# A mixture of experts sorted by pairs of experts in place of single experts

**Profile.** One profiled execution on the slowest core, in us unless ns is written; L12 is line 12 of the kernel. 1 busy time (PEld: TensorE's weight loads), 2 busy tenths in 40 slices (PEclk: granted clock), 3 DMA queues, 4 the chain that ended last, 5 costly groups with the idle time before them and its releaser, 6 DMA issues. The chain is left out here.

```text
span 808.7 us, 16943 instructions
## 1 busy us (share of the span) xinstructions
PE 778.0 (96%) x5859; PEld 662.0 (82%) x5859; DVE 418.6 (52%) x1265; ACT 453.3 (56%) x1475; POOL 281.9 (35%) x302
## 2 busy tenths in 40 slices
PE   7899999999999999999999999999899977999996
PEld 6788888888888888888888888888667867999885
DVE  5646455464646646453533545355758642333457
ACT  4766556565655767665656656556734433454221
POOL 1554225223412545452253235225201770000573
PEclk9999999999999999999999999999999997999999
DMA  7796000000000102000000000200050456664343
GB/s 217 277 426 214 2 0 0 0 0 0 0 0 1 54 26 80 1 6 22 0 0 26 0 0 9 95 1 27 2 201 32 183 194 199 208 204 150 97 131 105
DMA packets 33607, 64.53 MB, mean 80 GB/s; under 512 B 3412, under 2 KB 15060, under 8 KB 32980
## 3 DMA queue, kind: packets, MB, share of 16 engines
q1 hardware_dynamic: 29460, 51.27, 19.0%
q0 software_dynamic: 4096, 12.59, 4.6%
HBM read 38.02 MB, written 30.02 MB: 84 GB/s over the span
## 5 line engine op out<-in xcount | busy, mean ns | idle before, releaser
L438 POOL TENSOR_TENSOR prob<-prob,rsum 128x512 f32<-128x512 f32 x128 | 133.1, 1040 | 353.2 <-DVE rsum L650 353.2
L531 ACT ACTIVATE prob<-psS,nmin 128x128 f32<-128x128 f32 x512 | 180.7, 367 | 50.8 <-PE psT L782 41.4
L629 DVE CUSTOM_DVE_ANT_0 psS<-psS,mask 128x128 f32<-128x128 f32 x256 | 66.3, 320 | 79.9 <-PE psS L771 79.9
L531 ACT ACTIVATION_READ_ACCUMULATOR prob<-psS,nmin 128x1 f32 x512 | 105.1, 205 | 0.0
L632 DVE TENSOR_REDUCE nmin<-psS 128x4 f32<-128x512 f32 x64 | 43.8, 685 | 82.9 <-PE psS L771 82.6
L782 PE MATMUL psT<-ident,prob 128*128 128x128 f32 x512 | 80.3, 279 | 2.7 <-DVE oT_lo L612 2.7
L142 PE MATMUL psA<-wo_lo,oT_hi 128*128 128x256 f32 x256 | 77.1, 301 | 0.0
L509 ACT ACTIVATE v<-psW 128x512 f32<-128x512 f32 x64 | 38.2, 597 | 67.7 <-PE psW L144 67.7
L771 PE MATMUL psS<-kt,q 64*128 64x128 f32 x1024 | 74.4, 285 | 1.9 <-ACT prob L531 1.9
L782 PEld LDWEIGHTS psT<-ident,prob 128*128 128x128 f32 x512 | 58.5, 140 | 19.8 <-issue 3.4
L771 PEld LDWEIGHTS psS<-kt,q 64*128 64x128 f32 x1024 | 62.1, 187 | 13.3 <-issue 13.3
(11 more groups left out here) (284 smaller groups left out, 1935.6 us busy)
## 6 DMA issues: line engine op xcount, KB each, us to landing
hs<-above SPq DMA_DIRECT2D x1, 9984.0 KB, 30.1
stage<-hs SPq DMA_DIRECT2D x39, 256.0 KB, 2.8
ys<-z SPq DMA_DIRECT2D x39, 128.0 KB, 1.8
w_lo<-w_raw SPq DMA_DIRECT2D x4, 1024.0 KB, 7.9
stage<-ctxT SPq DMA_DIRECT2D x4, 512.0 KB, 4.1
out<-xres SPq DMA_DIRECT2D x16, 128.0 KB
xres<-x SPq DMA_DIRECT2D x3, 512.0 KB, 8.6
stage<-wq SPq DMA_DIRECT2D x2, 512.0 KB, 4.8
```

What stands on the lines that cost most here:

```text
L438: nc.gpsimd.tensor_tensor(prob[:, r, :], prob[:, r, :], rsum[:, r].unsqueeze(2).broadcast_to([P, TPG, P]), ALU.mult).then_inc(prob_done, 1)
L531: e = nc.scalar.activation(prob[:, n, :], flat(psS[:])[:, n * P:(n + 1) * P], ACT.Exp, bias=nmin[:, n:n + 1], scale=-1.0, accum_out=psums[ ...
L629: m = nc.vector.tensor_tensor_reduce(sc, sc, mask[:], 1.0, LARGE, ALU.add, ALU.min, nmin[:, i * TPG + n:i * TPG + n + 1])
```

**Old kernel.**

| what | value |
|---|---|
| median of 3 runs | 812.97 us (810.18 to 815.25) |
| the profiled execution | 810.43 us, its span 808.7 us |
| TensorE (PE) busy | 778.0 us, 96% of the span |
| VectorE (DVE) busy | 418.6 us, 52% |
| ScalarE (ACT) busy | 453.3 us, 56% |
| GpSimd (POOL) busy | 281.9 us, 35% |
| POOL line L1025 (scatters) in the chain that ended last | 4% of the span |
| loads `stage<-hs` | 39 of 256 KB each |
| stores `ys<-z` | 39 of 128 KB each |
| gathers `stage<-ys,slot` | 32, mean 1055 ns on POOL |

**Reference program.**

```python
def _swiglu(x):
    a, b = jnp.split(x, 2, axis=-1)
    return jax.nn.silu(a) * b
shared = _swiglu(flat @ w_in.T) @ w_out.T
g_probs = jax.nn.softmax(flat @ wg.T + gb, axis=-1)
g_idx = jnp.argmax(g_probs, axis=-1)
e_logits = flat @ we.T + eb
egid = jnp.arange(NUM_EXPERTS) // EXPERTS_PER_GP
masked = jnp.where(g_idx[:, None] == egid[None, :], e_logits, -jnp.inf)
...
topv, topi = jax.lax.top_k(p_expert, TOP_K)
w_se = jnp.zeros((S, NUM_EXPERTS), x.dtype).at[jnp.arange(S)[:, None], topi].add(topv)
h = _swiglu(flat @ w1.T)                    # 2048 x 512
for e in range(NUM_EXPERTS):
    routed = routed + h * w_se[:, e:e + 1] @ w2[e].T
return (shared + routed).reshape(Bs, Ts, C)
```

**Modification.** A token's two experts are taken as one of 12 sets (two groups, six pairs in each), and tokens are sorted by set. Every token has one slot, so there are 16 scatters and 16 gathers. The slots of a set are padded to tiles of 128, which makes 27 tiles; each passes through two experts (24 matmuls) into the two halves of a row of `ys`, now 512 wide. VectorE works out the set of each token in two rounds (`expert_pairs`), the counts have 12 columns in place of 8, and the expert of a tile is found through a table of steps. The additions at the end are ordered anew: the shared part of the last group is added last, half by half.

```diff
-NT = (CHOICES * B * S + NE * (P - 1)) // P
+PAIR_SETS = [(g * PER_GROUP + a, g * PER_GROUP + b)
+             for g in range(GROUPS) for a in range(PER_GROUP) for b in range(a + 1, PER_GROUP)]
+NC = len(PAIR_SETS)
+NT = (B * S + NC * (P - 1)) // P
...
-        ys = nc.dram_tensor("ys", [SLOTS, D], F32, kind="Internal").ap()
+        ys = nc.dram_tensor("ys", [SLOTS, CHOICES * D], F32, kind="Internal").ap()
...
+                    if j == LN_AT:
+                        nc.gpsimd.iota(expert_ids[:], pattern=[[1, NE]], base=0, channel_multiplier=0,
+                                       allow_small_or_imprecise_dtypes=True).then_inc(ffn_consts, 1)
+                        for n, pair in enumerate(PAIR_SETS):
+                            nc.gpsimd.memset(codes[:, n:n + 1], float(pair[0] * NE + pair[1])).then_inc(ffn_consts, 1)
+                            for c in range(CHOICES):
+                                nc.gpsimd.memset(next_expert[:, c, n:n + 1],
+                                                 float(PAIR_SETS[min(n + 1, NC - 1)][c] - pair[c])).then_inc(ffn_consts, 1)
...
-            Y_BANKS = [psT[:, 0, 0:D], psT[:, 1, 0:D], psW[:, 1, 0:D]]
+            Y_BANKS = [psT[:, 0, :], psT[:, 1, :], psW[:, 1, :]]
...
-                return z[:, i % BUFS, :]
+                return (flat(z[:, 0:2, :]), flat(z[:, 2:4, :]), above[:])[i % BUFS]
 
             def yg(n):
-                return chunk(LOADS + n % YGS // 2)[:, (n % 2) * D:(n % 2 + 1) * D]
+                return chunk(n % YGS)
...
-                sp.wait_ge(scattered, B * CHOICES * 16)
+                sp.wait_ge(scattered, B * 16)
...
-                        sp.wait_ge(shared_added, 2 * NGRP)
+                        sp.wait_ge(shared_added, 2 * (NGRP - 1) + T % TPG // 2 + 1)
...
-                    for c in range(CHOICES):
-                        d = nc.gpsimd.indirect_dma_start(
-                            hs[:, :], bass.IndirectOffsetOnAxis(ap=slot[:, c, T:T + 1], axis=0), h_slot(T), None,
-                            bounds_check=SLOTS - 1, oob_is_err=False)
-                        d.then_inc(scattered, 16)
+                    nc.gpsimd.indirect_dma_start(
+                        hs[:, :], bass.IndirectOffsetOnAxis(ap=slot[:, T:T + 1], axis=0), h_slot(T), None,
+                        bounds_check=SLOTS - 1, oob_is_err=False).then_inc(scattered, 16)
...
-                for n in range(B * CHOICES):
+                for n, T in enumerate(OUT_ORDER):
                     if n >= YGS:
-                        pool.wait_ge(added, n - YGS + 1)
-                    T, c = OUT_ORDER[n // CHOICES], n % CHOICES
+                        pool.wait_ge(added, CHOICES * (n - YGS + 1))
                     nc.gpsimd.indirect_dma_start(
-                        yg(n), None, ys[:, :], bass.IndirectOffsetOnAxis(ap=slot[:, c, T:T + 1], axis=0),
+                        yg(n), None, ys[:, :], bass.IndirectOffsetOnAxis(ap=slot[:, T:T + 1], axis=0),
                         bounds_check=SLOTS - 1, oob_is_err=False).then_inc(yg_in[n % YGS], 16)
...
-                def unselected():
-
-                    dve.wait_ge(sel_done, 2)
-                    nc.vector.tensor_scalar(unsel[:], sel[:].bitcast(F32), -BIG, BIG, ALU.mult,
-                                            ALU.add).then_inc(unsel_done, 1)
-                    nc.vector.tensor_tensor(wse[:], wse[:], sel[:].bitcast(F32), ALU.mult).then_inc(unsel_done, 1)
+                def expert_pairs(r):
+
+                    tiles = slice(ROUND[r][0], ROUND[r][-1] + 1)
+                    n = len(ROUND[r])
+                    link, linked = chain(pair_step, r * PSTEPS)
+                    ids = expert_ids[:].unsqueeze(1).broadcast_to([P, n, NE])
+                    low_, high_ = low[:, 0:n, :], high[:, 0:n, :]
+                    dve.wait_ge(sel_done, r + 1)
+                    link(nc.vector.tensor_scalar(unsel[:, tiles, :], sel[:, tiles, :], -BIG, BIG, ALU.mult, ALU.add))
+                    link(nc.vector.tensor_tensor(wse[:, tiles, :], wse[:, tiles, :], sel[:, tiles, :], ALU.mult))
+                    linked()
+                    link(nc.vector.tensor_tensor(low_, ids, unsel[:, tiles, :], ALU.add))
+                    link(nc.vector.tensor_tensor(high_, ids, unsel[:, tiles, :], ALU.subtract))
+                    linked()
+                    link(nc.vector.tensor_reduce(chosen_id[:, 0, tiles], low_, AX.X, ALU.min))
+                    link(nc.vector.tensor_reduce(chosen_id[:, 1, tiles], high_, AX.X, ALU.max))
+                    linked()
+                    link(nc.vector.scalar_tensor_tensor(code[:, tiles], chosen_id[:, 0, tiles], float(NE),
+                                                        chosen_id[:, 1, tiles], ALU.mult, ALU.add))
+                    linked()
+                    nc.vector.tensor_tensor(pairs[:, tiles, :], wide(code[:, tiles], NC),
+                                            codes[:].unsqueeze(1).broadcast_to([P, n, NC]),
+                                            ALU.is_equal).then_inc(pairs_done, 1)
...
-                    link(nc.vector.tensor_tensor(low, pos, unsel[:], ALU.add))
-                    link(nc.vector.tensor_tensor(high, pos, unsel[:], ALU.subtract))
-                    linked()
-                    link(nc.vector.tensor_reduce(chosen_pos[:, 0, :], low, AX.X, ALU.min))
-                    link(nc.vector.tensor_reduce(chosen_pos[:, 1, :], high, AX.X, ALU.max))
-                    linked()
-                    nc.vector.tensor_copy(slot[:], chosen_pos[:]).then_inc(slots_known, 1)
+                    link(nc.vector.tensor_tensor(own, pos, pairs[:].bitcast(F32), ALU.mult))
+                    linked()
+                    link(nc.vector.tensor_reduce(slot_of[:], own, AX.X, ALU.add))
+                    linked()
+                    nc.vector.tensor_copy(slot[:], slot_of[:]).then_inc(slots_known, 1)
 
...
+                    link, linked = chain(slot_step, 8)
+                    linked()
+                    link(nc.vector.tensor_tensor(passed, ends[0:1, :].unsqueeze(1).broadcast_to([1, NT, NC]),
+                                                 wide(slot_ids[:], NC), ALU.is_le))
+                    linked()
+                    for c in range(CHOICES):
+                        link(nc.vector.tensor_tensor(steps_to[c], passed, next_expert[:, c, :].unsqueeze(1).broadcast_to(
+                            [1, NT, NC]), ALU.mult))
+                    linked()
+                    for c in range(CHOICES):
+                        link(nc.vector.tensor_reduce(expert_of[:, c, :], steps_to[c], AX.X, ALU.add))
+                    linked()
+                    for c in range(CHOICES):
+                        link(nc.vector.tensor_scalar(expert_of[:, c, :], expert_of[:, c, :], float(PAIR_SETS[0][c]), float(D),
+                                                     ALU.add, ALU.mult))
...
                 def add_shared(g):
                     n = S_ORDER.index(g)
-                    dve.wait_ge(shared_mm, n + 1)
                     if n == NGRP - 1:
                         dve.wait_ge(added, AHEAD * CHOICES)
                     for i in range(2):
+                        dve.wait_ge(shared_mm, 2 * n + i + 1)
                         half = flat(xres[:, g * TPG + 2 * i:g * TPG + 2 * i + 2, :])
                         nc.vector.tensor_tensor(half, psA[:, i, :], half, ALU.add).then_inc(shared_added, 1)
 
                 def add_routed(i):
                     T = OUT_ORDER[i]
-                    if i < B - TPG or i >= AHEAD:
+                    if i < B - TPG:
                         dve.wait_ge(shared_added, 2 * (i // TPG + 1))
+                    dve.wait_ge(yg_in[i % YGS], 16 * (i // YGS + 1))
                     for c in range(CHOICES):
-                        n = i * CHOICES + c
-                        dve.wait_ge(yg_in[n % YGS], 16 * (n // YGS + 1))
                         if c:
-                            dve.wait_ge(added, n)
-                        nc.vector.scalar_tensor_tensor(xres[:, T, :], yg(n), weight[:, c, T:T + 1], xres[:, T, :],
+                            dve.wait_ge(added, i * CHOICES + c)
+                        nc.vector.scalar_tensor_tensor(xres[:, T, :], yg(i)[:, c * D:(c + 1) * D], weight[:, c, T:T + 1], xres[:, T, :],
                                                        ALU.mult, ALU.add).then_inc(added, 1)
 
                 residual(dve, L0 - 1, 1)
...
                 gate_maxima(0)
                 gate_ranks(0, between=3)
+                expert_pairs(0)
                 logits_copy(1)
                 dve.wait_ge(gate_copied, 2)
                 gate_maxima(1)
                 unit(4)
                 gate_ranks(1)
-                unselected()
+                expert_pairs(1)
                 unit(5)
                 slots()
                 unit(6)
...
-                for name, n in (("S01", 0), ("S02", 1), ("S03", 1), ("S10", 1), ("S11", 1), ("S12", 1), ("S13", 1), ("S20", 1), ("S21", 2), ("S22", 1),
```

(120 more changed lines are left out.)

**Forecast.** TensorE was taken to bound the feed-forward part almost everywhere. The terms -9 + 14.5 + 3 - 2 gave +6.5 us on 812.97; taking a little less, it predicted 818.5 us, 8 times in 10 between 811 and 827 us.

**Outcome.** The kernel now needs 1.1% more time.

The changed kernel takes 822.38 us (median of 10 runs, 819.93 to 824.85), the kernel before took 812.99 us beside it (10 runs, 810.18 to 815.6). The ratio is 1.0113, 95% interval 1.0096 to 1.0131: slower by 1.1%, 9.4 us. The profiled execution took 822.76 us, its span is 821.0 us.

The account below looks back on a forecast made before the run.

Parts of the forecast that it names:

- The hole ahead of the loop: TensorE's 10.3 us wait for the first slot tiles behind 32 scatters goes, apart from about 1 us: minus 9 us.
- The loop: Loop over tiles: 27 at 3.37 us, 91.0 us, against 75.3 plus about 1 us for lower clock: plus 14.5 us.
- VectorE's chain ahead of the loop: Before the loop: two expert_pairs rounds of about 2 us, half reaching TensorE, and slot_experts another 1 us: plus 3 us.
- The end: At the kernel's end: the last two tiles' additions no longer follow the shared part; four go: minus 2 us.
- The 1 us taken off the sum: On the summed +6.5 us: a little less is taken, as fixed waits in the tiles may shrink with their number.
- The strongest way to the other side: Ahead of and in the loop: VectorE's new chains fit its idle time, tiles cost only 3.2 us; kernel ends at 807 us.

**Why the prediction was near, and which of its terms was too small.**

The measured outcome is 9.4 us slower (ratio 1.0113), against 5.5 us forecast (818.5 us) with a range of 811 to 827 us. The time lies in the range, but the outcome held likeliest, within 1% either way (0.59), is not what came; slower by over 1% had 0.35, and the interval of the ratio reaches down to that 1%. The main cause: sorted by pairs, every tile of 128 tokens goes through two experts, so that 27 tiles are 54 products where 39 tiles were 39. The loop over the tiles is bound by TensorE and grew from 76.07 to 95.86 us, 19.8 us, which is more than the 11 us that the earlier end of the scatters gave back. That the loop sets the time was shown from both sides: with 24 tiles in place of 27 the changed kernel took 812.77 us, level with the kernel before (ratio 0.9996, 0.9979 to 1.0013), and with the second product left out of every tile it took 781.61 us.

- *The hole ahead of the loop, forecast as 9 us gained and 1 us of lower clock besides.* Right. TensorE had waited 10.3 us for the first tile behind 32 scatters; with the scatters of the second choices left out of the kernel before, which leaves 16, the time fell from 813.65 to 802.47 us, 11.2 us, and TensorE waited 0.68 us there. The clock's 1 us stood at the loop's start (3.21 us from the first transposes to the first matmul, 2.18 with 16 scatters) and not in the loop itself (76.07 and 76.85 us).
- *The loop, forecast as 3.37 us a tile, 91.0 us in place of 75.3, and put at 14.5 us more with the 1 us of clock taken off.* This term was too small: 3.550 us a tile, 95.86 us, 19.8 us more than before. The forecast added twelve matmuls of 0.12 us to the old tile and left out that a second expert needs a second load of its column offset into a register of TensorE's sequencer. With one load a tile for both products (both then take the first expert's columns) a tile took 3.275 us and the kernel 814.81 us, 7.6 us less than with two. So of the loop's 19.8 us the second load is 7.4 and the larger number of matmuls 12.4. Moved behind the first twelve matmuls the second load cost as much as ahead of them (822.03 us, 3.551 us a tile): it isn't hidden by what stands before it in the tile.
- *VectorE's chain ahead of the loop, forecast as 3 us.* The mechanism was right, the size was too small: 5.5 us in the profiled execution (71.56 us from the end of attention to the loop's first transposes, against 66.08 where only the scatters were halved). The step that failed is that half of each extra round on VectorE would be taken up by the two buffers of h, so that 1 us a round reaches TensorE. The first round took 1.8 us, near the 2 assumed, but TensorE waited 2.01 us for a unit of h behind it and 1.67 us for the second round, and reached the counting matmuls, which give the slots, 3.2 us later, not 2. In the run that only moved the second register load to a later place in the tile, with nothing changed ahead of the loop, the granted clock stayed at 1.00 and the stretch took 70.46 us: 4.4 us are the chain's own. In the changed kernel's own trace TensorE's clock was at its lower level, 1.2 GHz, for about 7 us behind the two waits, and that made up the other 1.1 us; the forecast had no term for it. With the counts two units later the stretch was 2.3 us shorter in the trace at the same clock, but the times (822.69 us) don't show a gain; how much of the 4.4 us could be had is open.
- *The end, forecast as 2 us gained because four additions no longer follow the shared part.* Right by the traces: from the first unit behind the loop to the end it is 55.60 us where it was 57.64, and the four additions had taken 2.06 us. No run undid this part alone.
- *The 1 us taken off the sum*, because fixed waits in the tiles might shrink with their number: with one register load a tile took 3.275 us, 0.1 under the 3.37 forecast, so something did shrink; the second load outweighed it.
- *The strongest way to the other side*, VectorE's chains in its idle time and 3.2 us a tile, would have needed both; neither held.

That the total came within 3.9 us owes something to luck: the hole gave back 1.2 us more than was forecast with its clock, which offset part of what the loop and VectorE's chain cost beyond their terms.

The sum of the stages between the two profiled executions is 11.8 us, between the medians 9.4: the kernels' runs scatter by about 5 us each, and one execution of each is not their median.

The Trainium skill bears on two of these. "TensorE: Matmul & The Clock Gate", section "Wait — 56ns, not 53.3ns?", gives 426.7 ns from start to start for 512 columns at 1.2 GHz and 215.7 ns at 2.4 GHz. The trace agrees at the lower clock (0.43 us) and is slower at the upper one, 0.23 us. "Runtime: NRT & Kernel Launch", section "Instruction fetch mechanics", puts a register load at about 200 ns, of loads from HBM in what the runtime adds around a kernel. Here the offset came from the on-chip memory, and a second load in a tile cost 275 ns of TensorE's time, of the same order; no run here times the load itself.

**What to carry to other kernels.**

Sorting by a set of experts halves the rows that are moved, but each padded tile is then paid once for every expert in the set: count products (tiles x experts), with the padding of the worst case, before counting DMAs. A gain at a wait is bounded by that wait, here 10.3 us and the clock behind it, however much work is removed from the engine that caused it. And when an inner loop of TensorE is nearly without gaps, each further value that its sequencer has to load into a register is a term of the sum, at 0.28 us here more than two matmuls of 256 columns.

**What the runs showed of the hardware that was not expected.**

- The price of a register load in TensorE's stream depends on how much stands between loads. With one load to 24 matmuls and 4 transposes it is not to be seen (3.275 us a tile, weight loads 65.00 of 65 us busy); with one to 12 and 4 a tile took 1.986 us, though a product of 12 matmuls at 0.119 us less than the 3.275 would be 1.85, so 0.14 us is over (about a third of it in the last four tiles, 2.12 to 2.26 us each, which nothing here explains); with two to 24 and 4 it is 0.275 us. In the kernel before, also with one to 12 and 4, the ten tiles that follow the hole show nothing, 0.35 us from the transposes to the first matmul as where a load is hidden, and the later ones up to 0.56. This fits a sequencer that runs ahead of the array and loses some of its lead at each load, but no run measured the lead; this explanation is argued only.
- The same waits do not always end in the same clock. With identical instructions ahead of the loop, TensorE waited 2.01 and 1.67 us with 3 us of work between the two waits, in five traces. In two the granted clock was 0.50 for about 7 us behind them (matmuls of 512 columns 0.43 us apart, then 0.23 again), in two for about 3 us, and in one it stayed at 1.00. The stretch up to the loop differed by 1.1 us only between the first two and the other three, so a short fall of the clock was taken up by waits that would have come anyway. One execution of a kernel can't show whether a reordering keeps the clock up.
